# Self-loops of three graph convolutions: ones on the diagonal of the count matrix in place of turned inputs

## The edit

The matrix of counts gets one half added on its diagonal before gcn0, so that the sums hold the node's own input; after a block's sums of gcn0 the half is taken off again, and after its sums in gru_last it is put on again for gcn1 and gcn2. DVE does this block by block in the new function `loops`. The turns of the inputs to gcn0, gcn1 and gcn2 are left out; those for sage1, sage2 and the first gated layer stay. The sums of all stages are scaled by ScalarE.

```diff
                 if kind.startswith("sage"):
                     own += ["xs_ready"]
-                if kind not in ("gru", "gcn2"):
+                if kind in ("gcn0", "sage1", "sage2"):
                     own += ["tf_done", "xt_ready"]
+                if kind in ("gcn0", "sage1", "gcn1"):
+                    own += ["loops_set"]
...
+            def loops(s, b):
+
+                if ("loops_set", s, b) not in plan:
+                    return
+                if s > 1:
+                    wait("agg_done", val("agg_done", s - 1, b))
+                op = ALU.subtract if STAGES[s][0] == "sage1" else ALU.add
+                k, m = START[b], chunks_of(b) - (b == NB - 1)
+                on = counts[0:P, k * (N + P):(k + m) * (N + P)].rearrange("p (k d) -> p k d", k=m)[:, :, 0:P]
+                i = dve.tensor_tensor(on, on, IH.rearrange("p (a d) -> p a d", a=1).broadcast_to([P, m, P]), op)
+                if b == NB - 1:
+                    on = AT[:, NC - 1, N - P:N]
+                    i = dve.tensor_tensor(on, on, IH, op)
+                i.then_inc(S["loops_set"], 1)
+
+            step(dve.tensor_scalar(IH, ident[0:P, 0:P], HALF, None, ALU.mult))
             dve.wait_ge(S["win_kept"], NQ)
+            for b in range(NB):
+                loops(1, b)
             dve.wait_ge(S["deg_mm"], 1)
...
-            def evac(s, b):
-                kind = STAGES[s][0]
-                if kind not in ("gcn0", "gcn1", "gcn2"):
-                    return
-                o_, m = cols(b)
-                wait("agg_done", val("agg_done", s, b))
-                wait("dense_done", before("dense_done", s, b))
-                wait("xt_ready", val("xt_ready", s - 1, b))
-                agg = ps[val("agg_done", s, b) % 2][:, 0:m]
-
-                scale = {"gcn0": si[:, 0:1], "gcn1": 1.0 / (SCALE * HALF), "gcn2": si[:, 2:3]}[kind]
-                made["ag_ready"] = made.get("ag_ready", 0) + 1
-                dve.scalar_tensor_tensor(AG[:, 0:m], agg, scale, XT[:, o_:o_ + m], ALU.mult,
-                                         ALU.add).then_inc(S["ag_ready"], 1)
...
-                evac(s, 0)
                 for b in range(NB):
-                    if b + 1 < NB:
-                        evac(s, b + 1)
                     elem(s, b)
+                    loops(s + 1, b)
...
                 agg = ps[g % 2][:, 0:m]
+                if first == 0 and ("loops_set", s, b) in plan:
+                    wait("loops_set", val("loops_set", s, b))
                 for k in range(first, last):
                     if b == 0 and k in START:
                         c = START.index(k)
-                        if s == 1:
-                            turn_rows(0, c)
                         wait("parts_done", val("parts_done", s - 1, c))
...
             def evac(s, b):
                 kind = STAGES[s][0]
-                if kind not in ("sage1", "sage2", "gru", "gru_last"):
+                if kind == "prep":
                     return
...
-                scale = si[:, 1:2] if kind == "sage2" else 1.0 / (SCALE * HALF)
+                scale = {"gcn0": si[:, 0:1], "sage2": si[:, 1:2], "gcn2": si[:, 2:3]}.get(kind, 1.0 / (SCALE * HALF))
                 wait("scales_ready", 1)
                 act.activation(AG[:, 0:m], agg, ACT.Copy, scale=scale).then_inc(S["ag_ready"], 1)
...
-            for b in range(NB):
-                keep_turned(0, b)
             for s in range(1, NS):
                 evac(s, 0)
```

More of the change, by code:

```diff
@@ L124, in build @@
         ones = at(o, 2, F16, P)
-        misc = o + 12
+        IH = at(o + 4, P, F16, P)
         DEGR = at(0, N, F16, NC)
@@ L215, in build @@
             "deg_mm deg_plus deg_root "
-            "stage_w rx_in rx_free parts_done agg_done ag_ready dense_done dense_free xs_ready xt_ready u_ready "
+            "loops_set stage_w rx_in rx_free parts_done agg_done ag_ready dense_done dense_free xs_ready xt_ready u_ready "
             "tn_done tn_free tf_done "
@@ L680, in _, with wait @@
             step(dve.tensor_scalar(sii, bi, 23, None, ALU.logical_shift_left), "scales_ready")
+            def wait(name, v):
+                if v:
+                    dve.wait_ge(S[name], v)
+            def loops(s, b):
[12 more added lines that the diff above has]
+            step(dve.tensor_scalar(IH, ident[0:P, 0:P], HALF, None, ALU.mult))
             dve.wait_ge(S["win_kept"], NQ)
+            for b in range(NB):
+                loops(1, b)
             dve.wait_ge(S["deg_mm"], 1)
@@ L689, in _ @@
             step(dve.reciprocal(dinv, sd))
-            def wait(name, v):
-                if v:
-                    dve.wait_ge(S[name], v)
-            def evac(s, b):
-                kind = STAGES[s][0]
-                if kind not in ("gcn0", "gcn1", "gcn2"):
-                    return
-                o_, m = cols(b)
-                wait("agg_done", val("agg_done", s, b))
-                wait("dense_done", before("dense_done", s, b))
-                wait("xt_ready", val("xt_ready", s - 1, b))
-                agg = ps[val("agg_done", s, b) % 2][:, 0:m]
-                scale = {"gcn0": si[:, 0:1], "gcn1": 1.0 / (SCALE * HALF), "gcn2": si[:, 2:3]}[kind]
-                made["ag_ready"] = made.get("ag_ready", 0) + 1
-                dve.scalar_tensor_tensor(AG[:, 0:m], agg, scale, XT[:, o_:o_ + m], ALU.mult,
-                                         ALU.add).then_inc(S["ag_ready"], 1)
             def each(m, fn, name=None):
```

## What the kernel has to compute

```python
# gcn: node sums with self-loops; sage and gated layers: node sums without
src_l = concat([src, loop]); dst_l = concat([dst, loop])
dinv = deg ** -0.5                                    # deg counts the loop
gcn  = segment_sum((x @ W)[src_l] * dinv[src_l] * dinv[dst_l], dst_l) + b
sage = (segment_sum(x[src], dst) / max(deg, 1)) @ W_l.T + b_l + x @ W_r.T
gru  = gru_cell(segment_sum((x @ w)[src], dst), x)

x = layernorm(x + prelu(gcn(x)))              # stage gcn0
x = layernorm(x + sage(relu(sage(x))))        # stages sage1, sage2
x = layernorm(x + (gru(gru(gru(gru(x)))) + x))   # stages gru, gru, gru, gru_last
x = layernorm(x + (gcn(leaky(gcn(x))) * gate + bias))   # stages gcn1, gcn2
```

## The kernel as it stood

| what | us |
|---|---|
| median of three runs | 1100.3 (1099.66 to 1100.72) |
| profiled execution: its own time | 1100.29 |
| profiled execution: span | 1098.5 |
| TensorE busy in the span | 947.0 (86%) |
| DVE busy | 577.0 (53%) |
| ACT busy | 297.3 (27%) |
| chain that ended last: on PE | 77% |
| chain that ended last: PE at L1011 (`spmm`) | 53% |

### One profiled run, no edit

One profiled execution on the slowest core, in us unless ns is written; L12 is line 12 of the kernel. 1 busy time (PEld: TensorE's weight loads), 2 busy tenths in 40 slices (PEclk: granted clock), 3 DMA queues, 4 the chain that ended last, 5 costly groups with the idle time before them and its releaser, 6 DMA issues.

```text
span 1098.5 us, 15251 instructions
## 1 busy us (share of the span) xinstructions
PE 947.0 (86%) x5501; PEld 572.1 (52%) x5502; DVE 577.0 (53%) x1403; ACT 297.3 (27%) x412; POOL 37.0 (3%) x47
## 2 busy tenths in 40 slices
PE   5565555555699999999999999999999999899994
PEld 4455445444356557556545544554565455456552
DVE  7699989775547523257433232331332456534376
ACT  1114668998100011111122211211221334200000
POOL 2011210110000000000000000000000000000000
PEclk9566775555799999999999999999999999999997
DMA  4100000000000000000100000000000000000001
GB/s 112 38 10 9 14 14 10 9 9 0 10 21 27 22 1 1 8 20 26 30 1 1 1 15 1 1 1 15 1 1 24 10 20 15 13 1 1 13 23 31
DMA packets 21339, 15.82 MB, mean 14 GB/s; under 512 B 1511, under 2 KB 20384, under 8 KB 21288
## 3 DMA queue, kind: packets, MB, share of 16 engines
q1 hardware_dynamic: 20104, 12.49, 4.1%
q0 software_dynamic: 1184, 2.62, 0.9%
HBM read 10.96 MB, written 3.99 MB: 14 GB/s over the span
## 4 chain that ended last, share of the span: by engine, by line
PE 77%; DVE 10%; issue 5%; ACT 4%; DMA 4%; POOL 0%; ACTq 0%; DVEq 0%; POOLq 0%; SPq 0%
PE windows L1011 53%; PE windows L968 4%; DVE arena L637 4%; PE windows L1032 4%; PE windows L1033 4%; PE windows L1040 2%; ACT counts L1124 2%; PE windows L1034 2%; PE windows L1035 2%; DMA arena<-in_edges,arena 2%; PE bank L1068 1%; ACT windows L1130 1%; PE bank L1058 1%; PE windows L1043 1%; DMA arena<-counts 1%
## 5 line engine op out<-in xcount | busy, mean ns | idle before, releaser
L1011 PE MATMUL windows<-counts,arena 125*128 125x500 f16 (+1 forms) x3150 | 611.7, 352 | 2.8 <-DVE arena L730 2.8
L1011 PEld LDWEIGHTS windows<-counts,arena 125*128 125x128 f16 x3150 | 306.0, 97 | 282.5 <-issue 4.5
L968 PE MATMUL windows<-arena 125*128 125x125 f16 x1088 | 113.1, 283 | 86.9 <-DVE arena L637 56.1
L637 DVE TENSOR_TENSOR arena<-arena 125x2000 f16<-125x2000 f16 x136 | 155.9, 1196 | 27.2 <-PE windows L968 25.5
L968 PEld LDWEIGHTS windows<-arena 125*128 125x128 f16 x1088 | 96.9, 129 | 102.8 <-DVE arena L637 86.4
L1124 ACT ACTIVATE counts<-windows 126x1000 f32 (+1 forms) x78 | 79.1, 1014 | 74.5 <-PE windows L968 74.4
L729 DVE TENSOR_SCALAR arena<-bank 125x512 f16<-125x512 f32 (+1 forms) x21 | 13.3, 634 | 155.7 <-PE bank L1058 155.7
L1130 ACT ACTIVATE windows<-arena 128x1000 f32<-128x1000 f32 x76 | 76.5, 1007 | 2.4
L1181 ACT ACTIVATE arena<-bank 128x500 f32<-128x500 f32 (+1 forms) x42 | 22.6, 538 | 149.2 <-PE bank L1068 149.2
L1174 ACT ACTIVATE arena<-windows 128x500 f32<-128x500 f32 (+1 forms) x35 | 18.8, 537 | 155.8 <-PE windows L1035 129.3
L707 DVE SCALAR_TENSOR_TENSOR arena<-windows,arena 128x500 f32<-128x500 f32 (+1 forms) x21 | 13.9, 663 | 81.7 <-PE windows L1040 56.1
(11 more groups left out here) (248 smaller groups left out, 754.8 us busy)
## 6 DMA issues: line engine op xcount, KB each, us to landing
arena<-in_x SPq DMA_DIRECT2D x1, 1562.5 KB
arena<-in_x SPq DMA_DIRECT2D x4, 250.0 KB
x<-arena SPq DMA_DIRECT2D x4, 250.0 KB
arena<-x SPq DMA_DIRECT2D x4, 250.0 KB
out<-arena SPq DMA_DIRECT2D x4, 250.0 KB
gate_weights<-counts SPq DMA_DIRECT2D x1, 768.0 KB, 3.6
arena<-gate_weights SPq DMA_DIRECT2D x4, 192.0 KB
arena<-in_whht SPq DMA_DIRECT2D x4, 192.0 KB
```

The source lines that it names most:

```text
L637: dve.tensor_tensor(LM[:, r, :, 0:P, :], IO2.rearrange("p (a n) k -> p a n k", a=1).broadcast_to([P, SB, P, 2]), key.rearrange("p (j a k) ...
L968: pe.matmul(to[i], LM[:, r, i // 2, :, i % 2], LM[:, r, SB // 2 + i // 2, 0:WC, i % 2], start=False, stop=False, skip_group_check=True).th ...
L1011: i = pe.matmul(agg, part[:, k, :], AT[:, k, o_:o_ + m], start=k == 0 and q == 0, stop=k == NC - 1 and q == len(pin) - 1)
```

## Measured

The edit hardly moved the run time (-0.49%).

The kernel takes 1095.43 us (median of six runs, 1094.0 to 1095.97) against 1100.35 us before (six runs, 1099.66 to 1102.17): a ratio of 0.9951, with an interval of 0.9938 to 0.9964, so 4.9 us less. The profiled execution of the changed kernel, the shortest of its six, took 1094.0 us with a span of 1092.2 us, 6.3 us shorter than the span before.

The account below looks back on a forecast made before the run. From the first aggregation on, TensorE's queue was taken to set the time, unless DVE or a load holds it. Savings of 2.25 + 1.7 + 2.7 + 0.5 = 7.1 us gave 1093.2 us, range 1091.5 to 1095.5.

Parts of the forecast that it names:

- The direction, and the reason given for it: Whole kernel: faster by over 0.2%, chance 0.92, because 75 transposes leave the queue of TensorE, which sets the time.
- Turns ahead of gcn0: Start of gcn0: the first turn fills a wait for DVE's first parts; the six others leave the chain, saving 2.25 us.
- Turns in gcn1: In gcn1: all seven turns leave TensorE's chain, saving 2.7 us.
- Turns in gru_last: In gru_last: six turns leave the chain, saving 2.4 us; the seventh hides behind the bias load that lands last.
- Additions in gru_last: Near the end of gru_last: DVE is the chain, and two additions, behind blocks 4 and 5, cost 0.7 us.
- The other 19 additions behind slack: Eight additions ahead of gcn0 fit DVE's 10 us wait for the degrees; those behind gcn0's blocks have slack: no cost.
- The rival of 24 additions on the chain: DVE lacks slack behind gcn0 and gru_last: 24 additions at 0.6 us add 14.4 against 7.9 saved, 1107 us; slower: 0.03.
- The price of an addition: DVE's additions of half-ones: 0.2 to 0.5 us for three chunks, between the f16 comparison and the f32 addition by element.
- The scaling on ScalarE: At the kernel's end: scaling the sums moves from DVE to mostly idle ACT, so DVE's last chain opens about 0.5 us earlier.
- A late rise of the clock: At the first sums: without the turn just ahead, TensorE's clock may rise late; likeliest reason for less gain, no size given.

## Review

### Why the prediction came out as it did

The main cause of the measured outcome is TensorE's time for the turns, the 75 transposes of the inputs that stood in its queue. With the turns alone left out of the old kernel (and their copies and the own inputs with them) it took 1094.04 us against 1100.16; with the turns alone put back into the changed kernel it took 1103.08 us. The direction, and the reason given for it, were right; 7.1 us were forecast, and 4.9 measured (5.4 when the kernel was run again), at the slow edge of the range of 1091.5 to 1095.5 us. The median stayed inside by 0.07 us, which is partly luck: a mis-sized term took 0.6 us of the forecast gain, and another 1 to 1.5 us are missing for a reason that the runs do not settle.

- *Turns ahead of gcn0, six of seven count, 2.25 us.* The two profiled executions, before and changed, show 2.16 us, with the first turn filling a wait, as forecast.
- *Turns in gcn1, all seven, 2.7 us.* All four traces without them show 2.67 us.
- *Turns in gru_last, 2.4 us, the seventh hidden behind the bias load.* DVE's last parts of gru_last came 2.42 us earlier with the turns alone left out.
- *Additions in gru_last: "two additions, behind blocks 4 and 5, stand on it: minus 0.7 us".* This is the step that failed. Five stand on the chain, behind blocks 1 to 5 of the seven (counted from 0), and cost 1.3 us, so that this stage gained 1.08 us where 1.7 were forecast. DVE's operations that release the next `dense` stand behind the addition in its queue, and there was almost no slack there already: before the change TensorE's first `dense` matmuls at 893.83 us took 0.91 us where 0.84 is usual. Each addition holds DVE 0.34 us for four chunks and 0.27 us for three, start to start, so five hold it 1.56 us; about a quarter of a microsecond fell into slack that was left, 0.2 us of it behind block 3. Three pairs of traces agree: 1.32 us (changed kernel against turns alone left out), 1.34 us (turns put back against before) and 1.37 us (additions moved one step later into a wait, which brought the kernel to 1093.55 us from 1094.77).
- *The other 19 additions behind slack.* They cost nothing that the traces show: from the load of the degrees to the first sums it was 13.65 us with eight of them and 13.66 before, and from gcn0's third block to gru_last's fourth, with eight more of them, 555.73 us in both. In gru_last TensorE ran on without a wait behind block 0, and the two behind block 6 come after the last parts. The rival of 24 additions on the chain, and 1107 us, is out.
- *The price of an addition, between 0.2 and 0.5 us for three chunks.* It was 0.27 us start to start, and by its record 356 ns for 375 elements, 423 for 500 and 291 for 250, so 0.53 ns for an element. The Trainium skill, VectorE: DVE Perf Modes, section The perf-mode tier table (the rule you actually need), has a two-input operation (`tensor_tensor`) on bf16 in SBUF at twice the rate of one on f32. This case's trace agrees for f16, as an f32 addition in SBUF (L819) took 0.68 us for 500 elements and 0.55 for 375, 1.04 ns for an element.
- *The scaling on ScalarE, 0.5 us at the end.* It gave 0.45 us in the two profiled executions; with the scaling left on DVE the last stretch kept 21.41 us of its 21.47.
- *A late rise of the clock as the likeliest reason for less gain.* It is one reason in one of the two traced executions of the changed kernel, which differ by 1.25 us there and by 0.79 us at the end of gru_last. The mechanism given, the missing turn ahead of the first sums, is not borne out. Counted from the first sums, the clock rose after 3.1 us in the kernel before and after 5.2 us with the turns put back, both with that turn; in the four traces without it, it rose after 2.7 to 5.9 us.

The terms by the traces (gcn0, gru_last, gcn1, the end), 2.16 + 1.08 + 2.67 + 0.45 = 6.36 us, are what two executions show whose clock rose within 0.2 us of each other after the first sums and stayed at 2.4 GHz at the end of gru_last. That the medians show 1 to 1.5 us less fits executions in which the clock rises late or falls, but only two executions of the changed kernel and one of the kernel before were traced. How often each kernel meets either, and whether the change makes it more frequent, stays open. The mean granted clock of a whole run does not tell: of the changed kernel's six runs the shortest (1094.0 us) had 0.891, and two of the three longest (1095.83 and 1095.91 us) had 0.893. The start of the first sums varies too, between 287.10 and 287.79 us in the six traces.

### What to carry to other kernels

Where TensorE runs without waits, a small operation taken out of its queue pays its full start-to-start time: 0.43 us for four transposes, and 6.1 us where the 75 alone were left out, some of which had lain in waits. Work that takes its place on another engine is free only where that engine has slack in its order of issue, not in its share of busy time: DVE was busy half of the span, and five of 24 additions still cost 1.3 us. Look for what stands behind the new operation in the queue and who waits for it, and put it into a wait that the engine already has.

### What the runs showed of the hardware

The granted clock did not follow the program alone. The same kernel had its clock rise from 1.2 to 2.4 GHz 3.3 us after its first sums in one execution and 5.9 us in another, which made that stretch 1.25 us longer. After the same 2.5 us wait of TensorE the clock was still at 2.4 GHz in one execution and at 1.2 GHz in the other, and over the six traces (five kernels) it was at 2.4 GHz in three and at 1.2 GHz in three. Where it was at 1.2 GHz, the next twelve matmuls took 4.29 to 4.39 us, where twelve at 0.211 us each, as elsewhere in the trace, make 2.54. A shorter path does not always keep its gain past such a wait: with the additions moved, DVE's last parts came 1.37 us earlier, and the next stage's third block of sums only 0.70 us, as the clock had fallen in that execution.
